# Three of the eight groups of an FFN's second product as seven quarter products

**Trace summary.** How to read it: one execution, slowest core, us unless ns; L and a number is a source line. 1 busy time by engine, 2 the same in 40 slices (tenths; PEclk the granted TensorE clock), 3 DMA queues, 4 the chain that set the end, 5 groups by cost and what they waited for, 6 DMA issues and landing times.

```text
span 485.2 us, 8663 instructions
## 1 busy us (share of the span) xinstructions
PE 474.3 (98%) x3000; PEld 324.7 (67%) x3000; DVE 300.5 (62%) x491; ACT 235.5 (49%) x452; POOL 94.8 (20%) x69
## 2 busy tenths in 40 slices
PE   8999999999999999999899999999999999999996
PEld 3688888888999999999865444444443444444442
DVE  2789956358454454544678899878777443344442
ACT  0326554454233332322588788888865333343330
POOL 2833290400000000000000000000002355544345
PEclk9999999999999999999999999999999999999999
DMA  8974522200449000000000276700002388888882
GB/s 293 387 280 165 183 88 86 88 1 1 86 87 173 0 1 0 0 0 0 2 1 0 101 319 288 325 13 0 0 0 88 104 307 309 316 292 288 303 307 110
DMA packets 38168, 65.41 MB, mean 135 GB/s; under 512 B 19056, under 2 KB 19200, under 8 KB 34560
## 3 DMA queue, kind: packets, MB, share of 16 engines
q1 hardware_dynamic: 37472, 64.04, 38.3%
q10 hardware_dynamic: 576, 1.05, 0.6%
q0 software_dynamic: 96, 0.01, 0.0%
HBM read 39.93 MB, written 20.97 MB: 126 GB/s over the span
## 4 chain that ended last, share of the span: by engine, by line
PE 93%; DVE 3%; ACT 1%; DMA 1%; issue 1%; DVEq 0%; ACTq 0%
PE bank L958 22%; PE bank L823 21%; PE bank L620 18%; PE bank L657 12%; PE bank L663 12%; PE bank L647 3%; PE bank L705 3%; PE bank L683 1%; DMA arena<-x_t 1%; ACT arena L1157 1%; DVE slot_max L1510 1%; DVE arena L1504 0%; ACT arena L1163 0%; DVE late_max L1731 0%; ACT bank L1150 0%
## 5 line engine op out<-in xcount | busy, mean ns | idle before, releaser
L596 POOL TENSOR_SCALAR arena<-arena,bq 128x512 f32<-128x512 f32 x32 | 54.0, 1702 | 328.0 <-DVEq L1806 276.4
L823 PE MATMUL bank<-arena,w_words 128*128 128x512 f16 (+1 forms) x512 | 112.5, 379 | 0.4 <-issue 0.4
L958 PE MATMUL bank<-arena,w2t 128*128 128x512 f16 x512 | 110.7, 379 | 0.5 <-DVE arena L1769 0.5
L1163 ACT ACTIVATE arena<-bank,bq,s_bits 128x512 f32<-128x512 f32 (+1 forms) x126 | 90.1, 766 | 21.8 <-PE bank L823 16.1
L958 PEld LDWEIGHTS bank<-arena,w2t 128*128 128x128 f16 x512 | 49.7, 98 | 61.5 <-DVE arena L1763 2.0
L823 PEld LDWEIGHTS bank<-arena,w_words 128*128 128x128 f16 x512 | 49.5, 98 | 58.5 <-issue 0.9
L1722 DVE TENSOR_REDUCE hid_parts<-arena 128x1 f32<-128x1024 f32 x60 | 70.7, 1216 | 13.0 <-ACT arena L1163 12.7
L657 PE MATMUL bank<-arena 128*128 x512 | 63.5, 277 | 0.0
L663 PE MATMUL bank<-arena 128*128 x512 | 62.4, 275 | 0.0
L657 PEld LDWEIGHTS bank<-arena 128*128 128x128 f32 x512 | 59.7, 192 | 0.6 <-issue 0.4
L663 PEld LDWEIGHTS bank<-arena 128*128 128x128 f32 x512 | 59.7, 192 | 0.0
(11 more groups left out here) (110 smaller groups left out, 359.9 us busy)
## 6 DMA issues: line engine op xcount, KB each, us to landing
spill<-arena SPq DMA_DIRECT2D x12, 1024.0 KB, 3.9
arena<-spill SPq DMA_DIRECT2D x12, 1024.0 KB, 8.1
arena<-w SPq DMA_DIRECT2D x8, 1024.0 KB, 5.1
arena<-x_t SPq DMA_DIRECT2D x32, 256.0 KB, 3.8
y_t<-arena SPq DMA_DIRECT2D x32, 256.0 KB, 2.1
arena<-x_t SPq DMA_DIRECT2D x7, 1024.0 KB, 8.8
arena<-x_t ACTq DMA_DIRECT2D x4, 256.0 KB, 5.6
arena<-wx SPq DMA_DIRECT2D x4, 256.0 KB, 5.4
```

The lines of the kernel that those rows point to most:

```text
L596: nc.gpsimd.tensor_scalar(xb[:, d], xb[:, d], bq2[:, d:d + 1], None, ALU.add).then_inc(xb_ready, 1)
L823: return nc.tensor.matmul(bank[:, at, :], w1t[:, k, f * P:(f + 1) * P], states_in[:, k, :], start=(k == 0), stop=(k == KT - 1))
L958: return nc.tensor.matmul(bank[:, 4 + d, :], w2t[:, f, d * P:(d + 1) * P], hq[:, f % HQ_RING, :], start=(f == 0), stop=(f == FT - 1))
L1163: return nc.scalar.activation(out[:, cols], bank[:, at, cols], ACT.Identity, bias=bq1[:, f:f + 1], scale=s1_bits[:, f:f + 1])
```

**Timings so far.**

| | us |
|---|---|
| median of 3 runs | 486.65 |
| lowest and highest of them | 486.13, 487.23 |
| the profiled execution | 487.11 |
| its span in the trace | 485.2 |

**Computes.**

```python
def _L0_cond_ref(x, h0, Wx, Wh, b):                # a recurrence over the tokens
    ...
def quant_linear(x, w, b):
    xq, s_in = quant_act_uint8(x)                  # integers 0..255 times a scale
    wq, s_w = quant_weight_int8_perchannel(w)      # integers -128..127 times a scale
    bq = quant_bias_int32(b, s_in, s_w)
    return jnp.einsum('btd,fd->btf', xq, wq) + bq
h = jax.nn.relu(quant_linear(x, w1, b1))
return quant_linear(h, w2, b2)
...
x = x + _L0_ffn_ref(_L0_cond_ref(x, cond_1024, Wx, Wh, b), w1, b1, w2, b2)
```

**Change tried.** The groups are taken in the order 4, 3, 0, 5, 1, 6, 2, 7 (`ORDER`; positions are counted n = 0 to 7). Positions 2, 4 and 6 (groups 0, 1 and 2) are computed "by quarters", the other five as before.

By quarters the hidden values of a group are cut in two along F and in two along the tokens, and w2 in two along F and in two along D. A product of two such 2 x 2 matrices of blocks is made from seven block products instead of eight, with sums of blocks ahead and behind (the scheme of Strassen and Winograd; all values are small integers, so sums are exact). One block product (`quarter_product`) is 16 matmuls of 256 columns into one PSUM bank. Four sums of w2 blocks are made once (`w2_sum`, into the place of w1), and four differences of hidden blocks for each group (`whole_sum`), all by DVE. Products 1, 3, 5 and 7 go on top of one another in bank 0, product 2 is in bank 1 and products 4 and 6 are in bank 2. DVE adds bank 0 to the output block after each step (`take`, two instructions of 256 columns; seven takes a group), and PE may write on into a bank only when it was taken (`quarter_taken`).

For such a group ACT makes all eight pairs of integers (`whole_pairs`), in place and ahead of time, instead of a ring shared by ACT and DVE. The residual tile `xb` exists twice, so that x is loaded two positions ahead; the fetches of spilled groups go to other places and are issued 2, 3, 3, 2 and 2 at positions 0 to 4, where SP issued two after each of the first six groups. The loops over groups are written out. The matmuls that keep PE going ahead of the second product read w2t instead of w1t.

```diff
+ORDER = (LAST, 3, 0, 5, 1, 6, 2, 7)
+BY_QUARTERS = (2, 4, 6)
+PLAIN = (0, 1, 3, 5, 7)
+HALF_F = FT // 2
+CHAIN_BANK, PLAIN_BANK, OTHER_BANK = 0, 1, 2
+TAKEN = 5
...
-        xb = part(last_tiles * GTOK, KT * GTOK).rearrange("p (k t) -> p k t", k=KT)
+        xb_pair = [part(at, KT * GTOK).rearrange("p (k t) -> p k t", k=KT)
+                   for at in (last_tiles * GTOK, 0)]
+        def xb(n):
+            return xb_pair[n % 2]
...
+        places = ([quarter_words, 2 * quarter_words]
+                  + [keep_at + 3 * keep_words + n * quarter_words for n in range(QUARTERS)]
+                  + [keep_at + n * quarter_words for n in range(QUARTERS)]
+                  + [keep_at + keep_words + n * quarter_words for n in range(2)])
...
+        def whole_ints(g, pair):
+            return part(keep_at + g * keep_words + pair * GTOK, GTOK, U16).rearrange(
+                "p (e t) -> p e t", e=2)
...
+        def w2_part(c, r):
+            return w2t[:, c * HALF_F:(c + 1) * HALF_F, r * HALF:(r + 1) * HALF]
+        def w2_sum(m):
+            area = w1_words[:, m * w2_words:(m + 1) * w2_words].bitcast(F16)
+            return area.rearrange("p (f n) -> p f n", f=HALF_F)
...
+            def fetch(k):
+                s, n = k // QUARTERS, k % QUARTERS
+                if k < 2:
+                    sp.wait_ge(relu_ready, PAIRS - len(OWN))
+                    sp.wait_ge(own_ready, len(OWN))
+                elif k < 2 + QUARTERS:
+                    sp.wait_ge(relu_ready, 2 * (PAIRS - len(OWN)))
+                    sp.wait_ge(own_ready, 2 * len(OWN))
+                else:
+                    sp.wait_ge(quarter_made, 7 if k < 2 + 2 * QUARTERS else 14)
+                sp.wait_ge(spilled[n], 16 * SPILL)
+                if s > 0:
+                    sp.wait_ge(fetched[n], 16 * s)
+                nc.sync.dma_start(part(places[k], quarter_words),
+                                  spill[s, :, n * piece:(n + 1) * piece]).then_inc(fetched[n], 16)
...
+                    if n > 1:
+                        sp.wait_ge(y_stored[d], (n - 1) * 16)
+                    nc.sync.dma_start(xb(n)[:, d], xTk_v[tokens(ORDER[n]), d]).then_inc(xb_landed[n % 2][d], 16)
...
+            load_again(0)
+            sp.wait_ge(relu_ready, 1)
+            sp.wait_ge(own_ready, 1)
+            load_again(1)
+            fetches = {0: (0, 1), 1: (2, 3, 4), 2: (5, 6, 7), 3: (8, 9), 4: (10, 11)}
+            for n in range(GROUPS):
+                if n == 0:
+                    for k in fetches[0]:
+                        fetch(k)
+                store(n)
+                if n + 2 < GROUPS:
+                    load_again(n + 2)
+                for k in fetches.get(n, ()) if n > 0 else ():
+                    fetch(k)
...
+            def quarter_product(at, weights, hidden_quarter, first=False):
+                for f in range(HALF_F):
+                    for j in range(2):
+                        mm = nc.tensor.matmul(bank[:, at, j * HALF:(j + 1) * HALF],
+                                              weights[:, f, j * P:(j + 1) * P], hidden_quarter[:, f, :],
+                                              start=(first and f == 0 and j == 0),
+                                              stop=(f == HALF_F - 1), skip_group_check=True)
+                mm.then_inc(quarter_made, 1)
+            def products_by_quarters(i):
+                g = ORDER[BY_QUARTERS[i]]
+                pe.wait_ge(whole_made, (i + 1) * PAIRS)
+                if i > 0:
+                    pe.wait_ge(y_ready, Y_RING + (BY_QUARTERS[i - 1] + 1) * KT)
+                quarter_product(CHAIN_BANK, w2_part(0, 0), whole_part(g, 0, 0), first=True)
+                quarter_product(PLAIN_BANK, w2_part(1, 0), whole_part(g, 1, 0), first=True)
+                pe.wait_ge(w2_sums, 2)
+                pe.wait_ge(whole_sums, 4 * i + 3)
+                pe.wait_ge(quarter_taken, TAKEN * i + 1)
+                quarter_product(CHAIN_BANK, w2_sum(1), whole_sum(g, 2))
+                quarter_product(OTHER_BANK, w2_sum(0), whole_sum(g, 1), first=True)
+                pe.wait_ge(w2_sums, 4)
+                pe.wait_ge(quarter_taken, TAKEN * i + 3)
+                quarter_product(CHAIN_BANK, w2_sum(2), whole_sum(g, 3))
+                pe.wait_ge(quarter_taken, TAKEN * i + 4)
+                quarter_product(OTHER_BANK, w2_sum(3), whole_part(g, 1, 1))
+                pe.wait_ge(whole_sums, 4 * i + 4)
+                pe.wait_ge(quarter_taken, TAKEN * i + 5)
+                quarter_product(CHAIN_BANK, w2_part(1, 1), whole_sum(g, 4))
+            for n in range(GROUPS):
+                if n in BY_QUARTERS:
+                    products_by_quarters(BY_QUARTERS.index(n))
+                else:
+                    second_products(PLAIN.index(n))
...
+            def whole_pairs(i, first, end):
+                g = ORDER[BY_QUARTERS[i]]
+                for pair in range(first, end):
+                    if pair > 0:
+                        act.wait_ge(whole_made, i * PAIRS + pair)
+                    nc.scalar.activation(whole_ints(g, pair), keep[:, g, 2 * pair:2 * pair + 2, :],
+                                         ACT.Relu, scale=s_hid_inv[:, 0:1]).then_inc(whole_made, 1)
...
+            ring_pair(0, 2)
+            ring_pair(0, 6)
+            whole_pairs(0, 0, 2)
             act.wait_ge(scales2_ready, 1)
-            with act.Fori(1, LAST) as g:
-                relus(g, lambda f: keep[:, g, f:f + 2, :])
-            relus(LAST, None)
-            with act.Fori(SPILLED[0], GROUPS) as g:
-                relus(g, lambda f: keep[:, g - SPILLED[0], f:f + 2, :],
-                      fetches=g - (SPILLED[0] - 1))
+            ring_pair(0, 10)
+            whole_pairs(0, 2, 4)
+            ring_pair(0, 14)
+            whole_pairs(0, 4, 6)
+            ring_pair(1, 2)
+            scale_output(0)
+            ring_pair(1, 6)
+            whole_pairs(0, 6, 8)
+            ring_pair(1, 10)
+            ring_pair(1, 14)
+            for i in range(len(BY_QUARTERS)):
+                ring_pair(i + 2, 2)
+                scale_output(i + 1)
+                ring_pair(i + 2, 6)
+                if i + 1 < len(BY_QUARTERS):
+                    whole_pairs(i + 1, 0, PAIRS)
+                ring_pair(i + 2, 10)
+                ring_pair(i + 2, 14)
...
+            def difference(g, m, a, b):
+                nc.vector.tensor_tensor(whole_sum(g, m), a, b, ALU.subtract).then_inc(whole_sums, 1)
+            def first_sums(i):
+                g = ORDER[BY_QUARTERS[i]]
+                dve.wait_ge(whole_made, (i + 1) * PAIRS)
+                difference(g, 1, whole_part(g, 0, 1), whole_part(g, 0, 0))
+                difference(g, 3, whole_part(g, 1, 1), whole_part(g, 0, 1))
+            def second_sums(i):
+                g = ORDER[BY_QUARTERS[i]]
+                dve.wait_ge(whole_sums, 4 * i + 1)
+                difference(g, 2, whole_part(g, 1, 1), whole_sum(g, 1))
+                dve.wait_ge(whole_sums, 4 * i + 3)
+                difference(g, 4, whole_part(g, 1, 0), whole_sum(g, 2))
+            def take(i, made, r, t, at, done):
+                n = BY_QUARTERS[i]
+                dve.wait_ge(quarter_made, 7 * i + made)
+                if made > 1:
+                    dve.wait_ge(quarter_taken, TAKEN * i + min(made - 1, TAKEN))
+                for j in range(2):
+                    d = 2 * r + j
+                    dve.wait_ge(xb_ready, n * KT + d + 1)
+                    block = xb(n)[:, d, t * HALF:(t + 1) * HALF]
+                    added = nc.vector.scalar_tensor_tensor(
+                        out=block, in0=bank[:, at, j * HALF:(j + 1) * HALF],
+                        scalar=s2_bits[:, d:d + 1], in1=block, op0=ALU.mult, op1=ALU.add)
...
+            ring_pair(0, OWN[2])
+            w2_sum_made(0, w2_part(0, 1), w2_part(1, 1), ALU.add)
+            ring_pair(0, OWN[3])
+            w2_sum_made(1, w2_sum(0), w2_part(0, 0), ALU.subtract)
+            ring_pair(1, OWN[0])
+            output(0, range(KT - 1))
+            ring_pair(1, OWN[1])
+            output(0, range(KT - 1, KT))
+            ring_pair(1, OWN[2])
+            w2_sum_made(2, w2_part(0, 0), w2_part(0, 1), ALU.subtract)
+            w2_sum_made(3, w2_part(1, 0), w2_sum(1), ALU.subtract)
+            ring_pair(1, OWN[3])
+            first_sums(0)
+            second_sums(0)
+            for i in range(len(BY_QUARTERS)):
+                output(i + 1, range(KT))
+                take(i, 1, 0, 0, CHAIN_BANK, quarter_taken)
+                take(i, 2, 0, 0, PLAIN_BANK, quarter_taken)
+                ring_pair(i + 2, OWN[0])
+                take(i, 3, 0, 1, CHAIN_BANK, quarter_taken)
+                take(i, 4, 1, 1, OTHER_BANK, quarter_taken)
+                ring_pair(i + 2, OWN[1])
+                take(i, 5, 1, 1, CHAIN_BANK, quarter_taken)
+                take(i, 6, 0, 1, OTHER_BANK, y_ready)
+                take(i, 7, 1, 0, CHAIN_BANK, y_ready)
+                ring_pair(i + 2, OWN[2])
```

(6 more changed lines are left out.)

188 lines of the change are left out of this document (89 added, 99 removed).

**Effect.** Run time went down by 1.0%.

The changed kernel takes **481.25 us** (median of 4 runs, 481.15 to 482.60); the kernel before took 486.44 beside it (486.13 to 487.23). The ratio is 0.9897 (95% interval 0.9876 to 0.9919), 5.2 us less, where 4.9 less and 481.8 were predicted. The profiled execution took 481.19 us, its span in the trace is 479.4.

What follows compares the result with a forecast made beforehand. The second product was taken as bound by the number and length of PE's matmuls; sparing 4.9 us, other terms costing nothing, gave 486.65 - 4.9 = 481.8 us. Range 481.0 to 482.8, chance 0.74.

Steps and rivals of the forecast that it cites:

- What PE is spared: Second product: 112 matmuls of 0.109 us make 12.21 us a group instead of 13.83; three groups save 4.9 us.
- A sum, c = 1.23: DVE's two-input operation on 2048 columns of 16-bit words, sum or difference, was taken to last 1.23 us.
- The rival of float32 speed: 16-bit words bring DVE's sums nothing: c = 2.29, PE waits 3.6 us, 485.4 us in all; chance 0.05.
- A take, 0.87: DVE's two instructions of 256 columns that add a bank to the output were taken to last 0.87 us.
- The cover of the chain: Products and takes through the banks: a take needs 1.12 of a product's 1.74 us, 0.62 to spare, no cost.
- The first group by quarters: Position 2, where DVE is most crowded before take 1: no wait of PE up to c = 1.68, 2.7 us over.
- 6c - 10.1: PE's wait in us for take 1 in position 2, with c the length of one DVE sum or difference.
- the slower rival: Sums slow on both counts, c = 3.2: PE waits 10.3 us in all, 492.1 us, a slower kernel; chance 0.07.
- Waits at the port: Differences of position 1 beside POOL: +0.35 us a sum costs nothing, +0.94 makes PE wait 2.9 us, 484.7; chance 0.08.
- DMA: x and three fetches after position 1 land at 413.7 us, needed before 416.9; over 2 us of cover, no cost.
- POOL's additions have more room: With x loaded a position earlier, POOL's four additions (7.05 us) were said to have more room, not less.

Runs made afterwards that it cites:

- e_none: The changed kernel with all eight groups plain, no quarter products, its new order and written-out loops kept: 486.47 us, ratio 0.9992 to the kernel before.
- e_one: The changed kernel with only position 2 by quarters, positions 4 and 6 plain: 484.49 us, ratio 0.9954 to the kernel before.
- e_takes2: The changed kernel with the two instructions of each take made twice, the first pair into an unused place: 484.66 us, ratio 0.9955 to the kernel before.
- e_hold: The changed kernel with POOL's four additions for position 2 held until the first four differences are made: 481.33 us, ratio 0.9899 to the kernel before.
- e_sums2: The changed kernel with each of DVE's sums and differences made twice: 490.75 us, ratio 1.0078 to the kernel before.
- e_diffs2: The changed kernel with only the four differences ahead of the first group by quarters made twice: 485.95 us, ratio 0.9994 to the kernel before.
- e_four_c: The changed kernel with position 7 also by quarters, group 7's four fetches behind position 4's stores and the next x load: 485.49 us, ratio 0.9967.
- e_four: The changed kernel with position 7 also by quarters, in banks 4 to 6: 487.53 us, ratio 1.0023 to the kernel before.

**Why the prediction was right.**

*What PE is spared.* Right, also in size: 12.22 us a group against 12.21, three times 1.62. `e_none` and `e_one` show that nothing else in the change brings more than 0.9 us. Of the bounds (0.108 to 0.119 for 256 columns) the value taken from four matmuls in a row held for 336.

*A sum, c = 1.23.* Right where DVE is alone: 1.21 to 1.23. It came from halving what the columns cost. This agrees with the 1224 ns that the page VectorE: DVE Perf Modes of the Trainium skill (its tier table) has for it. The rival of float32 speed fell.

*A take, 0.87.* Right: 0.88 for two instructions. The cover of the chain was predicted as 0.62 us; 0.66 to 0.67 lie between the end of a take and the product that waits for it, 0.05 of which the start takes, and `e_takes2` shows what lies behind it.

*The first group by quarters.* The step was right, its terms a little off: two of the four differences took 1.6 us beside POOL instead of 1.2, so of 2.7 us of room 1.9 were left (less the 0.78 that `e_hold` gives back). As a price for the wait, 6c - 10.1 gives 4.6 us for c = 2.45, twice the length alone, and 5.47 were measured; in `e_sums2` three of the doubled operations took 1.5 to 1.6 us beside POOL, which is most of the rest. As a price for time it did not: behind a wait of three us or more of PE come slower matmuls. So the slower rival had its point of decision too late. I had it from c = 2.7 on; `e_diffs2`, with 3.1 us of wait, already gave back all of the gain that can be told from noise (0.9994).

*Waits at the port.* There, but small: an operation of POOL held DVE's two-input one by 0.4 us (1.22 to 1.6), and POOL's own first grew from 1.56 to 3.50. The rule of the page SBUF — State Buffer of the Trainium skill (Who interferes with whom), a wait for a whole operation, fits POOL's, which grew by 1.94, more than one difference of 1.22. It doesn't fit DVE, which waited for 0.4 us beside additions of 1.6; here the measurement decides.

*DMA.* The three fetches landed in time, by the absence of any wait of PE, ACT or DVE on them at position 3. Of the next three ACT waited 1.93 us for one, at 426.5, and PE did not. But one sentence was **wrong**: that POOL's additions have more room since x is loaded a position earlier. I looked at the issue of the load and not at what it waits for, the stores out of the same place, which now stand behind fetches. The median time from a store's issue to its landing in the second product (last column, us) went from 2.1 to 6.0:

```profile
y_t<-arena SPq DMA_DIRECT2D x29, 256.0 KB, 2.1
```

```profile
y_t<-arena SPq DMA_DIRECT2D x32, 256.0 KB, 6.0
```

For the four issued from 435.7 on it was 10.4. For x of position 6 no room was left but the chain's own. That it cost only 0.45 us in one of two profiled executions was luck, not working.

*What I missed* besides is the end behind the last matmul, 0.9 us shorter in the profiled execution, for which the prediction counted nothing. In `e_none` it is as short without any quarter product. The median is only 0.3 us below the forecast, of the order of what runs of one kernel differ by, so that the forecast is this close is partly luck.

**What to carry to other kernels.**

When the bound engine at 98% is spared work, read the gain from its own instructions, and then walk each other engine's queue at its most crowded group: there a margin of 2 us is what decides. Of a load that is moved ahead, ask what it waits for in its place, and what stands ahead of that in the queue; of a fetch, ask when the first instruction that reads it comes up in its engine's queue, not when PE needs the data. Price a wait of PE of some 3 us, as measured here, at more than its length, or keep PE going through it.

**What the hardware showed that I had not expected.**

- After PE had stood, the granted clock fell behind the wait from its upper level of 2.4 GHz towards the lower one of 1.2: 0.66 in the stretch behind a wait of 3.11 us, 0.51 to 0.63 behind one of 3.16 (`e_four_c`, 454 to 462 us). Lost by it, over 64 matmuls of 7.15 us: 1.64 us (wait 3.11), 1.66 (2.58), 2.84 (3.16) and 2.47 (5.47). One wait of 3.28 us (`e_four`) cost nothing more, and two of the ten executions of `e_diffs2` kept a clock of 1.000 over the whole, so the loss is likely but not certain; what makes the difference was not tried.
- A two-input operation on 2048 columns of 16-bit words takes 1.22 us, and 1.6 beside one-input operations of POOL, whose own first grew from 1.56 to 3.50 us.
- Behind fetches of 1 MB on SP's queue a store of 256 KB took longer to land: 10.4 us behind two that were issued 0.9 us ahead of it, at 324 GB/s of all DMA (436 to 447 us), where the median before the change was 2.1.
